# K's split pieces stored sixfold and placed by head group, in place of one stored high piece read threefold and placed whole

## The edit

The two slot tables are exchanged (each product of pieces stays in the sum). K's high piece is stored three times, once for each slot, as Q's is, and K is placed by head group with the function that places Q: group 0 on SyncE's queue, group 1 on GpSimd's, each after all three stores of its part. In the first of the three attentions (POS) the placements of group 1 wait for K's group 0 of the second part. TensorE waits for one head group of K, not for all of it. The order of the events around it follows.

```diff
-SLOTS_Q = (2, 0, 1, 0, 1, 0)
-SLOTS_K = (0, 0, 0, 1, 1, 2)
+SLOTS_Q = (0, 0, 0, 1, 1, 2)
+SLOTS_K = (2, 0, 1, 0, 1, 0)
...
-        return [("proj_k", a, p), ks[0], k_places[0], ("proj_q", a, p), ("mid", "k", a, p), ks[1], ("low", "k", a, p), ks[2], ("mid", "q", a, p), ("low", "q", a, p),
-                ("proj_v", a, p), k_places[1], *qs, *q_places, *q_out]
-    return [("proj_k", a, p), ks[0], k_places[0], ("proj_q", a, p), qs[0], ("mid", "k", a, p), ("mid", "q", a, p), *q_out, ks[1], qs[1], ("low", "k", a, p),
-            ("low", "q", a, p), ks[2], qs[2], ("proj_v", a, p), k_places[1], *q_places]
+        return [("proj_k", a, p), ks[0], ("proj_q", a, p), ("mid", "k", a, p), ks[1], ("low", "k", a, p), ks[2], ("mid", "q", a, p), ("low", "q", a, p),
+                ("proj_v", a, p), *places("k", a, p), *qs, *places("q", a, p), *q_out]
+    return [("proj_k", a, p), ks[0], ("proj_q", a, p), qs[0], ("mid", "k", a, p), ("mid", "q", a, p), *q_out, ks[1], qs[1], ("low", "k", a, p),
+            ("low", "q", a, p), ks[2], qs[2], ("proj_v", a, p), *[e for g in range(2) for what in "kq" for e in places(what, a, p)[g::2]]]
...
-                ("place_k", POS, 0, 1), ("place_q", POS, 0, 0), ("place_k", POS, 1, 1), ("qh_make", 1, 0), ("qh_make", 1, 1),
+                ("place_k", POS, 0, 0), ("place_q", POS, 0, 0), ("place_k", POS, 1, 0), ("qh_make", 1, 0), ("qh_make", 1, 1),
                 ("mid", "q", POS, 1), ("low", "q", POS, 1),
-                ("place_q", POS, 0, 1)])
+                ("place_k", POS, 0, 1), ("place_q", POS, 0, 1), ("place_k", POS, 1, 1)])
...
-            src, rows = K3 if what == "k" else Q3, d_rows(a)
-            if what == "k" and part == 0:
-                engine.dma_start(slot_scratch["k", a, p][0], src[0:rows, 0, cols(p)]).then_inc(spread_high[p], 16)
-                return
...
+            src, slot_parts = (K3, SLOTS_K) if what == "k" else (Q3, SLOTS_Q)
+            used = [s for s in range(SLOTS) if slot_parts[s] == part]
+            step_ = used[1] - used[0] if len(used) > 1 else 1
+            dst = slot_scratch[what, a, p][used[0]:used[-1] + 1:step_, :, :].rearrange("s r t -> r s t")
+            engine.dma_start(dst, src[0:d_rows(a), part, cols(p)].unsqueeze(1).broadcast_to([d_rows(a), len(used), width(p)])
                              ).then_inc(spread[what, p], 16)
...
-        def place_key(engine, a, p, rest):
+        def place(engine, what, a, p, hg):
...
             if (a, hg) == (POS, 1):
-                engine.wait_ge(k_arrived[1, 1], 16 * landed[POS])
-            engine.wait_ge(spread["q", p], 16 * 3 * (a + 1))
+                engine.wait_ge(arrived["k", 1, 0], 16 * landed[POS])
+            engine.wait_ge(spread[what, p], 16 * 3 * (a + 1))
...
             for u in range(halves_in(a)):
                 c = half * u + nh * hg
+                h0 = c if what == "q" else nh * hg
+                src = slot_scratch[what, a, p].rearrange("s (d h) t -> (s d) (h t)", h=H)[:, width(p) * c:width(p) * (c + nh)]
+                dst_ = of_part(dst, p)[ROWS * u:ROWS * u + SLOTS * DHEAD[a], h0:h0 + nh, :].rearrange("r h t -> r (h t)")
+                engine.dma_start(dst_, src).then_inc(arrived[what, p, hg], 16)
...
-                    for n in sorted(mine):
-                        for rest in range(2):
-                            pe.wait_ge(k_arrived[n, rest], 16 * landed[a])
-                    pe.wait_ge(q_arrived[part_of(it), hg], 16 * landed[a])
+                    for what, part in [("k", n) for n in sorted(mine)] + [("q", part_of(it))]:
+                        pe.wait_ge(arrived[what, part, hg], 16 * landed[a])
```

More of the change, by code:

```diff
@@ L53 @@
 ROWS = 64
-SLOTS_Q = (2, 0, 1, 0, 1, 0)
-SLOTS_K = (0, 0, 0, 1, 1, 2)
+SLOTS_Q = (0, 0, 0, 1, 1, 2)
+SLOTS_K = (2, 0, 1, 0, 1, 0)
 SLOTS = len(SLOTS_Q)
-HIGHS = SLOTS_K.count(0)
 VC = 16
@@ L202, in proj @@
     q_out = [("q_out", p)] if a == POS else []
-    k_places, q_places = (places(what, a, p) for what in "kq")
     if p == NP - 1 and a != WINDOW:
-        return [("proj_k", a, p), ks[0], k_places[0], ("proj_q", a, p), ("mid", "k", a, p), ks[1], ("low", "k", a, p), ks[2], ("mid", "q", a, p), ("low", "q", a, p),
-                ("proj_v", a, p), k_places[1], *qs, *q_places, *q_out]
-    return [("proj_k", a, p), ks[0], k_places[0], ("proj_q", a, p), qs[0], ("mid", "k", a, p), ("mid", "q", a, p), *q_out, ks[1], qs[1], ("low", "k", a, p),
-            ("low", "q", a, p), ks[2], qs[2], ("proj_v", a, p), k_places[1], *q_places]
+        return [("proj_k", a, p), ks[0], ("proj_q", a, p), ("mid", "k", a, p), ks[1], ("low", "k", a, p), ks[2], ("mid", "q", a, p), ("low", "q", a, p),
+                ("proj_v", a, p), *places("k", a, p), *qs, *places("q", a, p), *q_out]
+    return [("proj_k", a, p), ks[0], ("proj_q", a, p), qs[0], ("mid", "k", a, p), ("mid", "q", a, p), *q_out, ks[1], qs[1], ("low", "k", a, p),
+            ("low", "q", a, p), ks[2], qs[2], ("proj_v", a, p), *[e for g in range(2) for what in "kq" for e in places(what, a, p)[g::2]]]
 def ffn(x, p, made, each):
@@ L442, in in_order @@
     spreads = {(what, p): [(f"spread_{what}", POS, p, part) for part in range(3)] for what in "kq" for p in parts}
-    order.some([("proj_k", POS, 0), spreads["k", 0][0], ("place_k", POS, 0, 0), ("proj_q", POS, 0), spreads["q", 0][0], ("warm", WARM_LATE[1]), ("turnx", 1),
+    order.some([("proj_k", POS, 0), spreads["k", 0][0], ("proj_q", POS, 0), spreads["q", 0][0], ("warm", WARM_LATE[1]), ("turnx", 1),
                 ("mid", "k", POS, 0), spreads["k", 0][1], ("mid", "q", POS, 0), spreads["q", 0][1],
                 ("low", "k", POS, 0), spreads["k", 0][2], ("low", "q", POS, 0), spreads["q", 0][2],
-                ("proj_v", POS, 0), ("proj_k", POS, 1), spreads["k", 1][0], ("place_k", POS, 1, 0), ("mid", "k", POS, 1), spreads["k", 1][1], ("low", "k", POS, 1),
+                ("proj_v", POS, 0), ("proj_k", POS, 1), spreads["k", 1][0], ("mid", "k", POS, 1), spreads["k", 1][1], ("low", "k", POS, 1),
                 spreads["k", 1][2], ("qh_make", 0, 0), ("qh_make", 0, 1), ("proj_q", POS, 1), ("proj_v", POS, 1),
-                ("place_k", POS, 0, 1), ("place_q", POS, 0, 0), ("place_k", POS, 1, 1), ("qh_make", 1, 0), ("qh_make", 1, 1),
+                ("place_k", POS, 0, 0), ("place_q", POS, 0, 0), ("place_k", POS, 1, 0), ("qh_make", 1, 0), ("qh_make", 1, 1),
                 ("mid", "q", POS, 1), ("low", "q", POS, 1),
-                ("place_q", POS, 0, 1)])
+                ("place_k", POS, 0, 1), ("place_q", POS, 0, 1), ("place_k", POS, 1, 1)])
     later = [*spreads["q", 1], ("place_q", POS, 1, 0), ("place_q", POS, 1, 1), ("q_out", 0), ("q_out", 1)]
@@ L469, in in_order @@
     order.some([("up", "xc", 0), *ups[0][:3], ("up", "xc", 1), *ups[0][3:6], ("warm", WARM_LATE[0]), ups[0][6], *ups[1][:6]])
-    order.some([e for e in heads[0] if e[0] != "place_q"] + [("warm", WARM_LATE[1]), ups[1][6]])
-    order.some([e for e in heads[0] if e[0] == "place_q"] + heads[1])
+    order.some(heads[0] + [("warm", WARM_LATE[1]), ups[1][6]] + heads[1])
     attention(order, WINDOW, [out(WINDOW, "xc", "xout", p) + losses("xout", p, ("outproj", WINDOW, "xout", p)) for p in parts])
@@ L480, in build @@
     q_scratch = nc.dram_tensor("q_scratch", (NT, 8, H, P), F32, kind="Internal").ap()
-    slot_scratch = {(what, a, p): nc.dram_tensor(f"slots_{what}{a}_{p}", (SLOTS if what == "q" else SLOTS - HIGHS + 1, DHEAD[a] * H, P * (hi - lo)), BF16, kind="Internal").ap()
+    slot_scratch = {(what, a, p): nc.dram_tensor(f"slots_{what}{a}_{p}", (SLOTS, DHEAD[a] * H, P * (hi - lo)), BF16, kind="Internal").ap()
                     for what in "kq" for a in (POS, FULL, WINDOW) for p, (lo, hi) in enumerate(PARTS)}
@@ L585, in build @@
         spread = {(what, p): sem(f"{what}_spread{p}") for what in "kq" for p in range(NP)}
-        spread_high = [sem(f"k_high{p}") for p in range(NP)]
-        k_arrived = {(p, rest): sem(f"k_in{p}_{rest}") for p in range(NP) for rest in range(2)}
-        q_arrived = {(p, hg): sem(f"q_in{p}_{hg}") for p in range(NP) for hg in range(2)}
+        arrived = {(what, p, hg): sem(f"{what}_in{p}_{hg}") for what in "kq" for p in range(NP) for hg in range(2)}
         q_stored, qh_masked = [sem(f"q_stored{p}") for p in range(NP)], sem("qh_masked")
@@ L681, in spread_out @@
                 engine.wait_ge(low_ready, ev.last("low", what, a, p).c["low"])
-            src, rows = K3 if what == "k" else Q3, d_rows(a)
-            if what == "k" and part == 0:
-                engine.dma_start(slot_scratch["k", a, p][0], src[0:rows, 0, cols(p)]).then_inc(spread_high[p], 16)
-                return
-            used = [n for n in range(SLOTS) if (SLOTS_K if what == "k" else SLOTS_Q)[n] == part]
-            first, step_ = used[0] - (HIGHS - 1 if what == "k" else 0), used[1] - used[0] if len(used) > 1 else 1
@@ L688, in spread_out @@
-            dst = slot_scratch[what, a, p][first:first + used[-1] - used[0] + 1:step_, :, :].rearrange("s r t -> r s t")
```

(30 more changed lines are left out.)

## What the kernel has to compute

```python
x = x + attn_a(layernorm(x))         # one head, causal
x = x + ffn(layernorm(x))
x = x + attn_b(layernorm(x))         # POS: 16 heads of 8, relative positions
x = x + ffn(layernorm(x))
x = x + attn_1a(layernorm(x))        # FULL: 16 heads of 4
x = x + adapters(layernorm(x))
x = x + attn_1b(layernorm(x))        # WINDOW: 16 heads of 8, 128 keys back
x = x + adapters(layernorm(x))

# in each of the three, per head
scores = einsum('bhid,bhjd->bhij', Q, K)   # then scale, mask, softmax, times V, out projection
```

## Where the time went without the edit

| what | value |
|---|---|
| timed runs | 380.27, 397.34, 398.54 us |
| profiled execution | 379.88 us |
| its span, slowest core (core 0) | 378.1 us |
| TensorE matmul busy | 316.9 us (84%) |
| VectorE busy | 230.3 us (61%) |
| ScalarE busy | 156.8 us (41%) |
| DMA share of the chain that ended last | 5% |
| SyncE's and GpSimd's DMA queues | 12.8% and 2.4% of 16 engines' span |

### One profiled run, no edit

The page is one execution under the profiler, slowest core; times in us unless marked ns, Lnnn a source line. Parts: engine busy times, 40 slices in busy tenths (PEclk is TensorE's granted clock), DMA queues, the critical chain, the costliest instruction groups (busy, mean ns, idle before and its releaser), DMA issues.

```text
span 378.1 us, 9799 instructions; the slowest of 8 cores (372.2 to 378.1 us)
## 1 busy us (share of the span) xinstructions
PE 316.9 (84%) x4083; PEld 264.3 (70%) x4083; DVE 230.3 (61%) x622; ACT 156.8 (41%) x356; POOL 40.5 (11%) x62
## 2 busy tenths in 40 slices
PE   7978657999999989978759999888885959997884
PEld 3767557899999878757656767766764837775663
DVE  4655852655544545742538888894558638885556
ACT  5635300444334352453205666565641204554640
POOL 4210112297003000000010000000000010000000
PEclk9769997999999999999968999999999678999999
DMA  5720164431040000002020000000000461000000
GB/s 137 212 93 2 43 156 131 114 91 23 3 114 2 2 2 2 2 24 56 2 76 3 3 2 2 3 2 2 0 3 0 109 168 32 4 2 2 0 2 29
DMA packets 11867, 15.61 MB, mean 41 GB/s; under 512 B 2160, under 2 KB 9968, under 8 KB 11168
## 3 DMA queue, kind: packets, MB, share of 16 engines
q1 hardware_dynamic: 10352, 12.98, 12.8%
q0 software_dynamic: 1440, 1.97, 2.4%
q10 hardware_dynamic: 32, 0.04, 0.1%
HBM read 11.24 MB, written 3.74 MB: 40 GB/s over the span
## 4 chain that ended last, share of the span: by engine, by line
PE 59%; DVE 16%; ACT 13%; DMA 5%; issue 5%; SPq 1%; ACTq 0%; DVEq 0%
PE SB L996 10%; PE MB L1109 9%; PE SB L1029 8%; PE SB L967 6%; ACT PT L1233 5%; PE SB L979 4%; DVE MX L1434 3%; PE TB L1019 2%; ACT sq L1333 2%; PE SB L971 2%; PE SB L891 2%; DMA slots_q<-Q 2%; PE SB L1050 1%; DVE xn L1497 1%; PE SB L1175 1%
## 5 line engine op out<-in xcount | busy, mean ns | idle before, releaser
L1233 ACT ACTIVATE PT<-SB 128x512 f32<-128x512 f32 x156 | 84.8, 594 | 106.6 <-PE SB L1029 106.6
L1434 DVE TENSOR_REDUCE MX<-SB 128x128 bf16<-128x512 f32 (+3 forms) x122 | 100.0, 824 | 27.8 <-PE SB L967 12.0
L1442 DVE TENSOR_REDUCE NM<-TB 128x2 bf16<-128x256 bf16 (+2 forms) x83 | 38.7, 466 | 36.4 <-PE TB L1019 36.1
L1029 PE MATMUL SB<-negident_b,NM 128*128 128x256 bf16 (+1 forms) x372 | 50.4, 264 | 6.0 <-DVE NM L1442 5.8
L996 PE MATMUL SB<-QH,W 128*128 128x128 f32 x320 | 48.9, 291 | 0.0
L967 PE MATMUL SB<-QO,KO 128*128 128x128 bf16 x368 | 35.4, 231 | 11.8 <-DMA QO<-slots_q 3.9
L996 PEld LDWEIGHTS SB<-QH,W 128*128 128x128 f32 x320 | 41.5, 196 | 0.0
L967 PEld LDWEIGHTS SB<-QO,KO 128*128 128x128 bf16 x368 | 23.5, 102 | 24.6 <-issue 11.8
L1029 PEld LDWEIGHTS SB<-negident_b,NM 128*128 128x128 bf16 x372 | 31.5, 100 | 13.1 <-DVE NM L1442 9.0
L1109 PE MATMUL MB<-PT,VO 128*16 128x128 f32 x1088 | 36.5, 274 | 1.8 <-DVE Krest L1506 0.8
L878 PE MATMUL TB<-ident_b 128*128 128x128 bf16 x479 | 33.9, 229 | 1.5 <-ACT rs L1248 1.5
(11 more groups left out here) (226 smaller groups left out, 412.7 us busy)
## 6 DMA issues: line engine op xcount, KB each, us to landing
QH<-q_scratch SPq DMA_DIRECT2D x3, 1024.0 KB, 6.9
W<-packed_dram SPq DMA_DIRECT2D x1, 1874.0 KB, 12.3
W<-packed_dram SPq DMA_DIRECT2D x1, 932.0 KB, 7.1
slots_q<-Q SPq DMA_DIRECT2D x4, 192.0 KB, 2.0
PT<-packed_dram SPq DMA_DIRECT2D x1, 640.0 KB, 7.3
slots_k<-K SPq DMA_DIRECT2D x10, 64.0 KB, 2.1
slots_k<-K SPq DMA_DIRECT2D x4, 128.0 KB, 1.9
slots_q<-Q SPq DMA_DIRECT2D x4, 128.0 KB, 2.6
```

Source lines behind the costliest of these rows:

```text
L1029: ins = pe.matmul(dst, NM[:, r, i:i + 1].broadcast_to([P, P]), negident_b[:, :].unsqueeze(1).broadcast_to([P, reps, P]), start=False, stop ...
L1233: act.activation(probs(a, 2 * it + hg)[:, t, h0:h0 + nh, i0:i0 + ni], slots(a, r)[:, t, :, :], ACT.Exp, scale=8.0 ** -0.5).then_inc(draine ...
L1434: ins = dve.tensor_reduce(dst, src, AX.X, ALU.max)
L1442: dve.tensor_reduce(NM[:, r, 0:q], TB[:, 0:P * q].rearrange("p (q j) -> p q j", q=q), AX.X, ALU.max).then_inc(rowmax_ready, 1)
```

## Measured

The edit saved 1.5% of the run time.

The kernel after takes 374.59 us (median of its undisturbed runs, 374.47 to 374.69), the kernel before 379.99 and 380.27 us: a ratio of 0.9854 with a 95% interval of 0.9826 to 0.9883, 5.5 us less.

What follows compares the result with a forecast made beforehand. Bound by hand-overs to each attention's scores, with TensorE idle while pieces are stored to DRAM and placed back. The terms sum to about -1.7 us on the profiled 379.88 us, near 378; predicted 378.2 us, range 374.0 to 383.5.

Steps and rivals of the forecast that it cites:

- the three terms: Hand-overs to the scores: third attention 2 us back less 0.5 us, first about -0.5 us, second +0.3 us.
- the third had the wrong sign: Second attention: last placement keeps its 96 KB, the other head group's 96 KB now run beside it: +0.3 us.
- long rows: Third attention: a few DMA engines finish K's long rows; twice the rows at half the length give 2 us back.
- one tenth or less: Third attention: DMA engines only a tenth busy or less in the last 2 us of Q's low-piece store.
- The charge of 0.5 us for the larger stores: Third attention: the extra 128 KB of K's high-piece stores takes 0.5 us off the 2 us back.
- the comparison: Second attention: 96 KB placement before against the same 96 KB with the other group's 96 KB beside it, +0.3 us.
- mechanism: First attention: 192 KB of K's high pieces leave the rush before the first score, 256 KB of stores join: about -0.5 us.
- The way to a slower kernel: All attentions: stores delay K placements about 1 us each, second group late 1 to 2 us more: 384 us; no separate chance.

## Review

### Why the prediction came out as it did

**The total.** Forecast was 1.7 us less, near 378 us, within 2%; measured is 5.5 us less, ratio 0.9854 (0.9826 to 0.9883). The direction and the range (374.0 to 383.5 us) held, with 374.59 us near its lower edge; the forecast was a third of the real size, so that it is the width of the range that covered the result. Two of the three terms were too small, and the third had the wrong sign.

**The main cause.** The gain lies in the three hand-overs from the last normalisation to the start of the scores, where TensorE waits for Q and K to pass through DRAM. Over eight cores the medians fell from 12.60 to 11.70 us (to the first score of the first attention), 13.60 to 11.94 us (to the first shift by the maxima in the second) and 13.46 to 11.08 us (to the first score of the third). The stages from one such normalisation to the next became 1.48, 1.18 and 2.41 us shorter, 5.07 of the 5.5 us. Two things did it, in about equal parts. First, the threefold read of K's high piece is gone; that is most of the gain in the third attention. With K's high piece stored three times, and K still placed whole by pieces, the kernel took 377.0 us (ratio 0.9923) and the second and third hand-over fell by 0.90 and 2.13 us. Second, K by head group, with TensorE waiting for one group and the other held back by a gate in the first attention: on top of that store it brings the rest (0.9923 to 0.9854), 1.61 us of it in the first stage. The exchange of the slot tables lies in this rest too; no run had it alone. The order matters: with the head groups alone, and the high piece still stored once and read threefold, the kernel took 380.5 us (ratio 1.0024), no gain at all. The kernel after with only that gate taken out took 377.7 us, and with only TensorE waiting for both groups 377.49. Each loses more of the time than of its stages (3.1 and 2.9 us against 2.2 and 1.8), so the parts are known to about 1 us and no better.

**The third attention: cause named too widely, size too small.** The forecast was 2 us back, less 0.5 us for the larger stores, because K's placements are long rows that a few DMA engines finish late. Measured: 2.38 us at the first score, 2.41 over the stage. It was not long rows in general, but the read with three copies outermost. When only that read was cut into three transfers of one copy, with bytes and addresses unchanged, the hand-over fell from 13.46 to 11.25 us, and each of the three copies of K's high piece landed in 3.5 us, the last of them some 4.5 us after the first was issued (an estimate), where one transfer had taken 7.0. The trace of before had a sign of it: 2 us at one or two tenths of the DMA engines' time (not one tenth or less, as the forecast read them) while that placement was open. It was no proof, as after the change 1.6 us at under one tenth are left ahead of the placements. The store of Q's low piece beside that read took 5.70 us; with the threefold store alone it took 4.18 us and with the three transfers 4.20. The Trainium skill ("DMA: Bandwidth & Descriptors", "Rules for kernel authors") states this: "a leading zero-stride broadcast of c copies" confines a DMA to at most c engines. The trace of before agrees with it: from 300.9 to 303.0 us, with the threefold read open, GpSimd's queue took 9.7% of sixteen engines' time, the work of 1.6 engines, and the page's bound is three of them. The charge of 0.5 us for the larger stores can't be seen here: with them the hand-over was 11.33 us, with the three transfers and the small store 11.25.

**The second attention: the sign was wrong.** The forecast was 0.3 us more, since the other head group's 96 KB would run beside the placement that is waited for. Measured: 1.66 us less at the first shift, 1.18 us over the stage. The failing step is the comparison: in the kernel before, that placement did not run alone either, and TensorE had to wait for its neighbour too. The GpSimd and SyncE timelines of before and after, in turn (start us, us, engine, line):

```profile
191.05 0.56 POOL L709 DMA_DIRECT2D KO<-slots_k  x1 [16.82 <-DMA slots_k<-K]
```

```profile
192.08 0.29 SPq L709 DMA_DIRECT2D KO<-slots_k  x1
```

```profile
189.58 0.50 POOL L702 DMA_DIRECT2D KO<-slots_k  x1 [18.73 <-DMA slots_k<-K]
```

```profile
189.32 0.29 SPq L702 DMA_DIRECT2D KO<-slots_k  x1
```

Before, GpSimd's 96 KB went out 1.03 us ahead of SyncE's, in the slow form, and TensorE needed both. After, both go out together and TensorE needs one. The runs price the parts: the store in place of the threefold read gave 0.90 us (13.60 to 12.70); waiting in the kernel after for both head groups gave 0.94 us back (11.94 to 12.88); placing K by slots, not by head groups, under that same wait took 1.02 us more (12.88 to 13.90). The last is not a part of the gain: with the threefold store alone K is also placed by slots, and 12.70 us were enough, as GpSimd's half goes out about 1 us ahead of SyncE's there and together with it in the other two.

**The first attention: mechanism right, a third of the size.** The forecast was 0.5 us, because K's high pieces leave the rush before the first score. Measured: 0.90 us at the first score and 1.48 us over the stage. What keeps the rush small is the gate that holds K's second head group until the first has landed. Without it the first score came after 12.66 us against 11.70, and the stage took 140.08 us against 138.71, as in the kernel before (12.60 and 140.19). So at the first score the gate is worth the whole gain. The threefold read in three transfers, stored once, also gave 1.64 us over this stage, and the threefold store with K placed whole gave nothing (140.32 us). Of the 1.8 us between those two (140.32 against 138.55) 0.8 lie ahead of the first score (12.57 against 11.79), which fits larger stores in the rush, though the two differ in the form of the read as well.

What lies behind the first score is TensorE's clock. Over the 4 us from the first score on, five of the eight cores had a mean granted clock of 0.50 before, that is 1.2 GHz all along, and none after (0.57 to 0.61 on five, 1.00 on three). In the eight kernels profiled, the 20 cores at 0.50 took 127.2 to 128.3 us from the first score to the end of the stage, and 40 of the other 44 took 126.6 to 127.1. The kernel with the threefold store alone had five cores at 0.50, the one with three transfers one, the one without the gate four. So the 0.58 us of the 1.48 that lie behind the first score go with that clock, and so does about 1 us of the 1.8. Whether an earlier first score brings the better clock, or chance does, no run shows.

**The way to a slower kernel** (larger stores delaying every placement, the second group arriving late, 384 us) did not come about. A store of unchanged size did slow down, from 2.8 to 5.0 us in the third attention, but the last thing waited for came sooner. In the first attention the second head group's units did not wait: on none of the eight cores does TensorE wait for a transfer from its first score to the end of the stage, and from the first shift to the last normalisation ahead of the second attention the median rose by only 0.20 us (118.19 to 118.39).

### What to carry to other kernels

Look at the outermost count of both sides of a small transfer before its bytes: a replicated read written as copies outermost took 7.0 us for 192 KB, three single copies 3.5 us each, and a store of three copies made the read 4.1 us; whatever is queued at the same time shares the loss. Storing the copies is the safer of the two: with copies of 8 rows both forms gained (2.2 and 2.1 us), with copies of 4 rows the three transfers gained nothing (13.78 us against 13.60) and the threefold store 0.90 us. In a rush of large stores, though, it gained nothing by itself (12.57 us to the first score against 12.60). Then split by what the consumer needs first, and hold the rest behind a gate until the urgent part has landed. When one placement's cost is compared before and after, list all transfers in flight in both kernels, not only the ones that the change adds.

### What the runs showed of the hardware

TensorE's clock can hide or feign a gain at such a hand-over. Busy time and granted clock (the first number after the engines' figures) of the kernel after, on core 0 from its first score and then on core 4 at and after its first score:

```profile
55.30:59.30 4.00, 3.96 (x32) 3.92 (x33) 0.00 (x0) 0.00 (x0) 2.90 (x6) 0.57 0.47 103
```

```profile
54.00:58.50 4.50, 4.47 (x68) 4.42 (x68) 0.19 (x1) 0.00 (x0) 3.24 (x6) 1.00 0.52 138
61.00:65.00 4.00, 3.94 (x33) 3.63 (x34) 1.56 (x2) 1.08 (x2) 0.00 (x0) 0.57 0.42 123
65.00:69.00 4.00, 4.00 (x61) 3.69 (x59) 2.17 (x4) 2.17 (x4) 0.00 (x0) 1.00 1.04 248
```

Core 0 starts its scores after 2.67 us of idle at a mean clock of 0.57, mostly the lower level of 1.2 GHz. Core 4 had waited 1.67 us and starts at the full 2.4 GHz, then has the same slow stretch some 7 us later. So core 4 reaches its first shift 18.58 us after the normalisation where core 0 takes 21.18 (0.99 us of it because its first score came sooner), and the work behind takes 119.94 against 118.40 us. The gain is to be read behind the slow stretch, by the stage, and not at the first shift. Even the stage is not free of it: core 3 of the kernel before has only the lower level in its first 4 us of scores and needs 128.07 us from the first score to the end of the stage, where core 0 of the kernel after needs 127.04.

```profile
56.57:60.57 4.00, 4.00 (x30) 3.93 (x31) 0.00 (x0) 0.00 (x0) 1.06 (x2) 0.50 0.42 113
```

The rows' form mattered beyond the threefold read. In the second attention, with two transfers of 96 KB issued together, 12 rows of 8 KB kept the hand-over 1.02 us longer than 24 rows of 4 KB; the transfer in the chain took 3.51 against 2.80 us. The Trainium skill ("DMA: Bandwidth & Descriptors", "Why a DMA increments its semaphore by 16 and not by 1") gives the number of engines as the largest divisor, up to 16, of both sides' slowest dimension. By it both forms would use 12 engines, so the number of engines would not tell them apart, and yet the measured hand-overs differ. Why is open: no view here names the engines of a single transfer. In the third attention the same rule makes 12 engines of 24 rows and 16 of 48, and there the difference, 0.43 us, was not clear of the spread of the cores.

Open too is the time, 0.60 us by the medians of that stretch, that came back between the second and third hand-over. That stretch took about 95.4 or about 96.0 us on the cores of every kernel, and after had the longer one, 95.73 to 96.10 us, on all eight; no run took this apart.
